# Attention plus FP4 feed-forward on one core: the second norm moved from GpSimd to VectorE, the first norm cut into pieces of two tiles, and every queue in a new order

## The chip, the cores and the metric

One core of one Trainium2 chip runs the kernel. The metric is the device time of one execution in microseconds, taken as the median over runs. The profiled execution is a separate one: it has a time of its own and a span, which goes from the first to the last recorded instruction.

## The reference

Input x is 1 x 2048 x 128 in float32 and is cut in 16 tiles of 128 rows. What is computed, without the softmax's usual wrapping:

```
x  = x + attention(layernorm(x))
x  = x + ffn(layernorm(x))

attention(x): q = x Wq' + bq;  k = x Wk' + bk;  v = x Wv' + bv
              s = q k'                              (2048 x 2048, one head of 128)
              t = 0.5 + 0.2 sigmoid(s) + 0.15 tanh(s) + 0.1 relu(s)
              softmax(t) v Wo' + bo
ffn(x):       h = silu(fp4(x) fp4(Wg)') * (fp4(x) fp4(Wu)')      (352 wide)
              fp4(h) fp4(Wd)'
fp4(a):       per block of 16: scale = max|a| / 6, each a / scale rounded to the
              nearest of 0, .5, 1, 1.5, 2, 3, 4, 6, sign kept, times scale
```

## The kernel before

Each of the five engines has one instruction stream, written out by hand (a few lines of it as a loop over j), and semaphores alone tie the streams together. A helper such as `theta(i, h)` stands for one or a few instructions on one engine: i is the tile of 128 rows (0 to 15), h the half of 1024 score columns, g a quarter of 512 columns, n a step of the quantization, b a PSUM bank, c a chunk of four tiles.

First part, the norm and the projections. SyncE loads x in four chunks of four tiles. VectorE takes `statistics(c)` (L721 to L726: four mean-and-variance pairs, then the epsilon). GpSimd raises the variance to the power of -1/2 (`inverse_deviations`, L276). Chunks 0 and 1 are normalized on VectorE (L732), chunks 2 and 3 on GpSimd (L282). TensorE transposes the tiles (L1150), ScalarE copies them out of PSUM (L445), TensorE makes k and q (`projection`, L1165), ScalarE writes a float16 high part (L455) and VectorE the float16 remainder (L739). TensorE first runs 13 products of the identity with itself (`idle_products`, L1289), whose results nobody reads. The FP4 form of the weights is made in this part too, on VectorE (`weight_scales`, L755 to L762), GpSimd (L292, L300 and others) and ScalarE.

Middle part. For each tile i: TensorE makes two halves of scores (`scores_half`, L1222, six products of 512 columns each); ScalarE takes tanh(s/2), tanh(s) and relu(s) of each half (L481, L484, L487); VectorE joins them (`tanh_sum` L790, `theta` L803, which also keeps the running maximum) and takes the maximum off (`below_maximum` L810, for the last tile four quarters L815); TensorE transposes a quarter at a time (L1229), ScalarE takes the exponential (L493), TensorE multiplies by the values (`values`, L1241), VectorE divides and adds the residual (L819, L824).

Second norm and feed-forward. VectorE takes mean and variance of the row tile (`statistics2` L829, `aggregate2` L833). GpSimd then does three things: adds the epsilon (`variance_eps2` L314), raises to -1/2 (`inverse_deviation` L318) and normalizes (`normalize2` L325). VectorE finds block maxima, scales and inverses (`row_maxima` L855, `row_scales` L863, `row_inverses` L869), GpSimd multiplies (`scaled_rows` L331), ScalarE takes magnitudes (L516), VectorE rounds (`round_up` L874, `round_off` L880), GpSimd multiplies back (`fp4_rows` L339), TensorE transposes (L1280), ScalarE copies (L526), TensorE makes gate and up (L1252, L1260), ScalarE a tanh (L499), VectorE h (`gate_tanh` L837, `times_up` L846), and in a later step, quantized beside the next rows, h goes through the down product (L1270) and is added to the residual (`result` L885) and stored by SyncE. Rows of tile i and the hidden values of tile i-2 share one step of quantization, apart from the last steps, where they are separate.

## Time and profile before

| | us |
|---|---|
| median of 3 runs (214.85 to 216.17) | 214.86 |
| the profiled execution, its own time | 215.69 |
| its span, first to last instruction | 213.9 |
| around the span | 1.8 |
| VectorE busy | 183.4 (86%) |
| TensorE busy, ends modelled | 197.2 (92%) |
| ScalarE busy | 161.2 (75%) |
| GpSimd busy | 88.2 (41%) |

Busy time is the sum of recorded instructions. A matrix product's end is modelled, so TensorE's busy share says less about how close it is to its own limit than the other engines' shares do. L numbers are lines of the kernel before. DVE is VectorE, ACT ScalarE, PE TensorE, PEld its weight loads, POOL GpSimd.

### The profile page before, as it was taken

Reading aid. Unit: us, or ns where it says so; the run is one execution under the profiler, and the core shown is the slowest. Engines: PE = TensorE matmul, PEld = TensorE weight load, DVE = VectorE, ACT = ScalarE, POOL = GpSimd, SP = SyncE. Lnnn points to the kernel's source line nnn. Section 1 sums busy time; section 2 is a strip of 40 time slices with the busy share of each in tenths; the row PEclk is TensorE's granted clock in tenths of the full one; section 3 lists DMA queues with packets and bytes.
Section 4 is the critical chain, followed back from the end, with each engine's and each line's share of the span. In section 5 each row is a group of like instructions: output and inputs, shape, how many; then the busy total and the mean of one; then the engine's idle time right before and its main releaser. Section 6 shows DMA issues by size and latency. Waiting matters only on the chain.

```text
span 213.9 us, 3951 instructions
## 1 busy us (share of the span) xinstructions
PE 197.2 (92%) x1338; PEld 157.0 (73%) x1338; DVE 183.4 (86%) x390; ACT 161.2 (75%) x240; POOL 88.2 (41%) x130
## 2 busy tenths in 40 slices
PE   7597789999999999999999999999999998987894
PEld 7444558776977777878778878777778887985784
DVE  1946999989899898989898989898999999949770
ACT  2136899999979979898989899769799987533320
POOL 1497630782373414141414141614241333376431
PEclk9759999999999999999999999999999999999999
DMA  5600000000000000000000000000000000000000
GB/s 149 200 9 0 2 3 0 0 5 0 0 0 5 0 0 5 12 0 15 0 14 3 12 0 15 2 12 0 15 0 12 5 8 5 2 15 10 26 15 25
DMA packets 4921, 3.21 MB, mean 15 GB/s; under 512 B 870, under 2 KB 4390, under 8 KB 4902
## 3 DMA queue, kind: packets, MB, share of 16 engines
q1 hardware_dynamic: 4326, 2.71, 4.4%
q10 hardware_dynamic: 576, 0.26, 0.4%
q8 instruction: 11, 0.18, 0.3%
q14 instruction: 8, 0.07, 0.1%
HBM read 1.92 MB, written 1.05 MB: 14 GB/s over the span
## 4 chain that ended last, share of the span: by engine, by line
DVE 42%; POOL 15%; issue 11%; PE 11%; ACT 2%; DVEq 0%; POOLq 0%; ACTq 0%
DVE th L790 11%; POOL qsrc L325 6%; DVE ub L803 6%; DVE ub L810 6%; POOL rs L318 4%; DVE qv L874 3%; POOL qv L331 2%; DVE qsrc L846 2%; PE ps L1241 2%; PE ps L1270 2%; DVE qsc L855 2%; PE ps L1222 2%; DVE ga L837 2%; POOL ve L314 2%; DVE st L829 1%
## 5 line engine op out<-in xcount | busy, mean ns | idle before, releaser
L1241 PEld LDWEIGHTS ps<-vo,probT 128*128 128x128 f32 x512 | 63.8, 192 | 5.8 <-ACT probT L493 0.6
L1241 PE MATMUL ps<-vo,probT 128*128 128x129 f32 x512 | 67.4, 276 | 0.6 <-ACT probT L493 0.6
L493 ACT ACTIVATE probT<-ps 128x512 f32<-128x512 f32 x64 | 38.4, 610 | 7.4 <-PE ps L1229 6.8
L1229 PE MATMUL ps<-ident,ub 128*128 128x128 f32 x256 | 37.9, 275 | 1.8 <-DVE ga L837 0.9
L790 DVE SCALAR_TENSOR_TENSOR th<-th 128x1024 f32<-128x1024 f32 x32 | 38.9, 1216 | 0.0
L481 ACT ACTIVATE th<-ps 128x1024 f32<-128x1024 f32 x32 | 33.0, 1031 | 4.3 <-PE ps L1222 4.1
L1229 PEld LDWEIGHTS ps<-ident,ub 128*128 128x128 f32 x256 | 29.6, 141 | 8.1 <-DVE ga L837 3.1
L339 POOL TENSOR_TENSOR qdst<-qv,qsc 128x480 f32<-128x480 f32 (+2 forms) x19 | 17.5, 923 | 42.4 <-DVE qv L880 42.4
L487 ACT ACTIVATE ps<-ps 128x1024 f32<-128x1024 f32 x32 | 33.6, 1050 | 0.0
L484 ACT ACTIVATE th<-ps 128x1024 f32<-128x1024 f32 x32 | 33.1, 1034 | 0.0
L331 POOL TENSOR_TENSOR qv<-qsrc,qsc 128x480 f32<-128x480 f32 (+2 forms) x19 | 16.7, 879 | 36.0 <-DVE qsc L869 36.0
L1222 PE MATMUL ps<-kT_hi,qT_hi 128*128 128x512 f16 x64 | 19.1, 380 | 3.6 <-DVE kT_lo L739 2.5
L803 DVE CUSTOM_DVE_ANT_0 ub<-ps,th,rmax 128x1024 f32<-128x1024 f32 x16 | 20.2, 1260 | 0.4
L803 DVE CUSTOM_DVE_ANT_0 ub<-ps,th 128x1024 f32<-128x1024 f32 x16 | 19.5, 1218 | 0.6 <-DVE th L790 0.2
L516 ACT ACTIVATE qm<-qv 128x480 f32<-128x480 f32 (+2 forms) x19 | 10.3, 541 | 12.8 <-POOL qv L331 12.8
L810 DVE TENSOR_SCALAR ub<-ub,rmax 128x2048 f32<-128x2048 f32 x15 | 19.3, 1286 | 0.1
L1222 PE MATMUL ps<-kT_hi,qT_lo 128*128 128x512 f16 x64 | 19.0, 379 | 0.0
L1222 PE MATMUL ps<-kT_lo,qT_hi 128*128 128x512 f16 x64 | 19.0, 379 | 0.0
L855 DVE TENSOR_REDUCE qsc<-qsrc 128x30 f32<-128x480 f32 (+2 forms) x19 | 10.9, 573 | 8.6 <-POOL qsrc L325 8.5
L526 ACT COPY ffT<-ps 128x512 f32<-128x512 f32 (+2 forms) x19 | 9.9, 520 | 9.5 <-PE ps L1280 7.0
L325 POOL TENSOR_SCALAR qsrc<-xbo,mv,rs 128x128 f32<-128x128 f32 x16 | 14.0, 874 | 1.6
L1252 PE MATMUL ps<-wguT,ffT 128*128 128x352 f32 x32 | 12.5, 472 | 2.3 <-ACT ffT L526 2.3
(94 smaller groups left out, 296.8 us busy)
## 6 DMA issues: line engine op xcount, KB each, us to landing
x_sb<-in_L_attn_x_dram SPq DMA_DIRECT2D x4, 256.0 KB, 5.5
out_dram<-xbo SPq DMA_DIRECT2D x16, 64.0 KB, 1.7
wgu_in<-in_L_ffn_w_gate_dram SPq DMA_DIRECT2D x1, 176.0 KB
wgu_in<-in_L_ffn_w_up_dram SPq DMA_DIRECT2D x1, 176.0 KB
wd_in<-in_L_ffn_w_down_dram SPq DMA_DIRECT2D x1, 176.0 KB, 6.3
w_in<-in_L_attn_Wk_dram ACTq DMA_DIRECT2D x1, 64.0 KB, 4.1
w_in<-in_L_attn_Wq_dram ACTq DMA_DIRECT2D x1, 64.0 KB, 4.8
w_in<-in_L_attn_Wo_dram ACTq DMA_DIRECT2D x1, 64.0 KB, 5.2
```

The lines of the kernel that those rows point to most:

```text
L325: nc.gpsimd.tensor_scalar(qsrc[:, n % 2, 0:D], xbo[:, i, :], mv2[:, 0:1], rs2[:, :], ALU.subtract, ALU.mult).then_inc(s_nm, 1)
L331: nc.gpsimd.tensor_tensor(blocks(qv[:, n % 2, c]), blocks(qsrc[:, n % 2, c]), over(scales_of(n)[:, 2, :]), ALU.mult).then_inc(s_v, 1)
L481: nc.scalar.activation(th1[:, i % 2, half(h)], scores[h], ACT.Tanh, scale=0.5)
L484: nc.scalar.activation(th2[:, i % 2, half(h)], scores[h], ACT.Tanh).then_inc(s_tanh[h], 1)
L487: nc.scalar.activation(scores[h], scores[h], ACT.Relu).then_inc(s_relu[h], 1)
L493: nc.scalar.activation(probT[:, i % 2, bank_cols(g)], ps[:, b, :], ACT.Exp, scale=0.1).then_inc(s_exp[g], 1)
L790: nc.vector.scalar_tensor_tensor(out=t, in0=th2[:, i % 2, half(h)], scalar=1.5, in1=t, op0=ALU.mult, op1=ALU.add).then_inc(s_sum[h], 1)
L803: nc.vector.tensor_tensor_reduce(out=ub[:, i % 2, half(h)], in0=scores[h], in1=th1[:, i % 2, half(h)], scale=1.0, scalar=start, op0=ALU.ad ...
L810: nc.vector.tensor_scalar(t, t, rmax[:, i % 2, 1:2], None, ALU.subtract).then_inc(s_below, 1)
L1222: ins = nc.tensor.matmul(scores[h][:, c], q[:, cols], k[:, kc], start=first, stop=last)
L1229: ins = nc.tensor.transpose(ps[:, b, (t % 4) * P:(t % 4 + 1) * P], ub[:, i % 2, t * P:(t + 1) * P], ident[:, :])
L1241: ins = nc.tensor.matmul(ps_pv, probT[:, i % 2, t * P:(t + 1) * P], vo[:, t, 0:VC], start=t == 0, stop=t == NT - 1)
```

## The change

What it does, by part:

- Second norm: adding the epsilon and normalizing go from GpSimd to VectorE; raising to -1/2 stays on GpSimd and gets one more wait, for the normalization of the tile before.
- First norm: statistics, power and transposes in pieces of two tiles (q = 2c + p) instead of four. Six pieces are normalized on VectorE; pieces 5 and 7 on ScalarE, for which VectorE makes a shift `nmr`. GpSimd normalizes none.
- Weight scales: the block maximum, the scales and the inverse become three helpers that are placed apart in VectorE's stream.
- 19 idle products at the start instead of 13, 9 more ahead of the first softmax transposes, and other counts near the end (3, 7, 9, 3, 2 for 7, 4, 2, 8, 2).
- TensorE, VectorE, ScalarE and GpSimd have their helpers in a new order throughout. SyncE's is the same.

The core of the diff; the reordered streams are cut to the repeated loops and to the places that the prediction names:

```
-            def variance_eps2(i):
-                pool.wait_ge(s_mv, i + 1)
-                nc.gpsimd.tensor_tensor(ve2[:, :], mv2[:, 1:2], eps_col[:, :], ALU.add).then_inc(s_ve, 1)
             def inverse_deviation(i):
                 pool.wait_ge(s_ve, i + 1)
+                wait(pool, s_nm, i)
                 nc.gpsimd.tensor_tensor(rs2[:, :], ve2[:, :], minus_half[:, 0:1], ALU.pow).then_inc(s_rs, 1)
-            def normalize2(i):
-                ...
-                nc.gpsimd.tensor_scalar(qsrc[:, n % 2, 0:D], xbo[:, i, :], mv2[:, 0:1], rs2[:, :],
-                                        ALU.subtract, ALU.mult).then_inc(s_nm, 1)
...
@@ GpSimd @@
-            for j in range(6, 11):
+            for j in range(6, 10):
                 fp4_rows(j - 4)
-                variance_eps2(j - 3)
-                inverse_deviation(j - 3)
-                normalize2(j - 3)
                 scaled_rows(j - 3)
+                inverse_deviation(j - 2)
...
@@ ScalarE @@
+            def normalize(c, p):
+                q = 2 * c + p
+                act.wait_ge(s_nmr, sum(z <= q for z in NORM_ACT))
+                for i in range(2 * q, 2 * q + 2):
+                    nc.scalar.activation(xn[:, i, :], x_sb[:, i, :], ACT.Identity, bias=nmr[:, i:i + 1],
+                                         scale=rstd1[:, i:i + 1]).then_inc(s_xn_act, 1)
...
@@ VectorE @@
+            def statistics(c, p):
+                q = 2 * c + p
+                dve.wait_ge(s_xin[c], 16)
+                (as before, over tiles 2q and 2q + 1)
+            def shift(c, p):
+                q = 2 * c + p
+                dve.wait_ge(s_rstd1, q + 1)
+                nc.vector.scalar_tensor_tensor(out=nmr[:, 2 * q:2 * q + 2], in0=mv1[:, 2 * q:2 * q + 2, 0], scalar=-1.0,
+                                               in1=rstd1[:, 2 * q:2 * q + 2], op0=ALU.mult, op1=ALU.mult).then_inc(s_nmr, 1)
+            def variance_eps2(i):
+                dve.wait_ge(s_mv, i + 1)
+                nc.vector.tensor_scalar(ve2[:, :], mv2[:, 1:2], EPS, None, ALU.add).then_inc(s_ve, 1)
+            def normalize2(i):
+                n = step_of_rows(i)
+                dve.wait_ge(s_rs, i + 1)
+                wait(dve, s_v, last_rows(n) + 1)
+                nc.vector.tensor_scalar(qsrc[:, n % 2, 0:D], xbo[:, i, :], mv2[:, 0:1], rs2[:, :],
+                                        ALU.subtract, ALU.mult).then_inc(s_nm, 1)
...
@@ VectorE, first part @@
+            statistics(0, 0) statistics(0, 1) normalize(0, 0) statistics(1, 0) normalize(0, 1) statistics(1, 1)
+            normalize(1, 0) statistics(2, 0) normalize(1, 1) statistics(2, 1) normalize(2, 0) statistics(3, 0)
+            shift(2, 1) statistics(3, 1) remainder("k", 0, 7) normalize(3, 0) shift(3, 1)
+            remainder("k", 1, 1) remainder("q", 0, 0) value_bias_columns() gate_up_maxima() down_maxima()
+            gate_up_scales() remainder("k", 2, 4) output_bias(7) down_scales() remainder("k", 3, 5)
+            down_inverses() tanh_sum(0, 0) gate_up_inverses() theta(0, 0) ...
@@ VectorE, the loop @@
+            for j in range(6, 10):
+                variance_eps2(j - 3)
+                round_off(j - 4)
+                if j >= 8:
+                    result(j - 8)
+                theta(j - 1, 1)
+                normalize2(j - 3)
+                below_maximum(j - 1)
+                row_maxima(j - 3)
+                tanh_sum(j, 0)
+                row_scales(j - 3)
+                theta(j, 0)
+                row_inverses(j - 3)
+                inverse_denominator(j - 2)
+                gate_tanh(j - 4)
+                residual(j - 2)
+                times_up(j - 4)
+                statistics2(j - 2)
+                tanh_sum(j, 1)
+                aggregate2(j - 2)
+                round_up(j - 3)
...
@@ VectorE, from the last tile's scores on @@
+            theta(15, 1) normalize2(13) below_maximum_quarter(15, 0) row_maxima(13) ... aggregate2(14)
+            variance_eps2(14) times_up(12) below_maximum_quarter(15, 3) round_up(13) normalize2(14)
+            round_off(13) row_maxima(14) ... times_up(13) variance_eps2(15) row_maxima(15) row_scales(15)
+            normalize2(15) row_inverses(15) result(10) row_maxima(16) ...
@@ TensorE @@
+            idle_products(19, 7)
+            row_transposes(0, 0, 4)
             weight_transposes(5)
+            row_transposes(0, 1, 4)
+            row_transposes(1, 0, 6)
+            projection("q", 0, 0)
+            row_transposes(1, 1, 6)
             projection("k", 0, 7)
...
+            scores_half(1, 0)
             value_rows(3, 5)
+            idle_products(9, 6)
+            transposes(0, 0, 4)
             scores_half(1, 1)
...
+            for j in range(6, 10):
+                values(j - 2, 0)
+                transposes(j - 2, 3, 5)
+                values(j - 2, 1)
+                ffn_transposes(j - 4, 4)
+                values(j - 2, 2)
+                scores_half(j, 1)
+                gate(j - 4)
+                values(j - 2, 3)
+                up(j - 4)
+                scores_half(j + 1, 0)
+                transposes(j - 1, 0, 4)
+                transposes(j - 1, 1, 5)
+                if j >= 7:
+                    down(j - 7)
+                transposes(j - 1, 2, 4)
```

## Rows read from the trace of the kernel before

**Rows 1.** One period of the middle: busy us (instructions) of PE, PEld, DVE, ACT, POOL; clock, DMA.
```profile
111.62:122.16 10.54, 10.43 (x76) 8.51 (x75) 9.86 (x20) 9.21 (x15) 3.56 (x5) 1.00 0.03 8
```

**Rows 2.** Timeline of one period, VectorE and GpSimd: start, us, engine, line.
```profile
103.34 1.21 DVE L790 SCALAR_TENSOR_TENSOR th<-th 128x1024 f32<-128x1024 f32 x1
...
104.99 0.56 POOL L318 TENSOR_TENSOR rs<-ve,minus_half 128x1 f32<-128x1 f32 x1
...
106.48 0.65 DVE L855 TENSOR_REDUCE qsc<-qsrc 128x30 f32<-128x480 f32 x1 [0.57 <-POOL qsrc L325]
...
112.22 0.65 DVE L880 SCALAR_TENSOR_TENSOR qv<-qm,qv 128x480 f32<-128x480 f32 x1
...
112.95 1.00 POOL L339 TENSOR_TENSOR qdst<-qv,qsc 128x480 f32<-128x480 f32 x1 [3.13 <-DVE qv L880]
...
113.88 1.21 DVE L790 SCALAR_TENSOR_TENSOR th<-th 128x1024 f32<-128x1024 f32 x1
```

**Rows 3.** Chain that ended last, TensorE's parts: start, length, line, products.
```profile
162.62 0.69 PE ps L1252 x2
163.32 0.89 PE ps L1241 x8
164.21 1.29 PE ps L1222 x6
...
166.40 0.67 PE ps L1270 x6
167.07 0.44 PE ps L1229 x4
...
203.19 0.59 PE ps L1260 x2
```

**Rows 4.** Waits of VectorE by line, whole span: us in total, times, longest.
```profile
DVE qsc L855 <- POOL qsrc L325: 8.5, 16, 1.2
...
DVE qT_lo L739 <- ACT qT_hi L455: 1.8, 1, 1.8
DVE kT_lo L739 <- ACT kT_hi L455: 1.5, 3, 1.0
DVE bo_rows L752 <- PE ps L1179: 1.2, 1, 1.2
```

**Rows 5.** The same view, 20 to 182.1 us alone.
```profile
DVE qsc L855 <- POOL qsrc L325: 7.0, 13, 0.7
```

**Rows 6.** Timeline of the first part, VectorE: the norm.
```profile
4.78 0.88 DVE L721 BATCH_NORM_STATS2 stats<-x_sb 128x6 f32<-128x128 f32 x4 [4.78 <-DMA x_sb<-in_L_attn_x_dram]
...
5.97 0.17 DVE L726 TENSOR_SCALAR mv<-mv 128x4 f32<-128x4 f32 x1
...
10.00 1.11 DVE L732 TENSOR_SCALAR xn<-x_sb,mv,rstd 128x128 f32<-128x128 f32 x4
```

**Rows 7.** TensorE's granted clock in the first part, columns as in rows 1.
```profile
7.00:8.00 1.00, 0.00 (x0) 0.00 (x0) 0.97 (x9) 0.00 (x0) 0.44 (x2) 1.00 0.31 70
...
14.00:15.00 1.00, 1.00 (x3) 0.36 (x2) 0.08 (x1) 0.04 (x1) 1.00 (x2) 0.50 0.00 0
```

**Rows 8.** Timeline of the first part: idle products, projections, weight scales beside GpSimd.
```profile
1.51 4.88 PE L1289 MATMUL ps<-ident 128*128 128x128 f32 x26 [1.51 <-POOL ident L266]
...
10.52 2.05 PE L1165 MATMUL ps<-xnT,wT 128*128 128x512 f32 x2 [0.77 <-ACT xnT L445]
...
18.83 0.19 DVE L758 TENSOR_SCALAR wgu_s<-wgu_s 88x64 f32<-88x64 f32 x1
...
19.55 1.02 PE L1165 MATMUL ps<-xnT,wT 128*128 128x512 f32 x2
...
22.64 1.37 DVE L758 TENSOR_SCALAR wd_s<-wd_s 128x22 f32<-128x22 f32 x1
22.70 2.10 POOL L287 TENSOR_TENSOR xbo<-x_sb,bo_rows 128x128 f32<-128x128 f32 x5
```

**Rows 9.** Timeline near the end: the block maxima of tile 14.
```profile
189.41 0.65 DVE L855 TENSOR_REDUCE qsc<-qsrc 128x30 f32<-128x480 f32 x1 [1.19 <-POOL qsrc L325]
```

More of the change, by code:

```diff
@@ L356, in _ @@
-            residual_row(7)
-            residual_row(8)
-            variance_eps2(0)
+            residual_row(5)
+            multiply_down()
+            for i in range(6, 11):
+                residual_row(i)
             inverse_deviation(0)
-            normalize2(0)
-            residual_row(9)
-            divide_down()
-            residual_row(10)
+            scaled_rows(0)
+            inverse_deviation(1)
+            fp4_rows(0)
             residual_row(11)
-            scaled_rows(0)
@@ L1000, in _ @@
-            inverse_denominator(9)
-            residual(9)
-            statistics2(9)
-            times_up(7)
-            aggregate2(9)
-            theta(11, 0)
+                round_up(j - 3)
+            variance_eps2(7)
+            round_off(6)
+            theta(9, 1)
+            normalize2(7)
+            below_maximum(9)
+            tanh_sum(10, 0)
+            row_maxima(7)
+            gate_tanh(6)
+            theta(10, 0)
+            inverse_denominator(8)
+            row_scales(7)
@@ new lines, in _ @@
+            residual(8)
+            row_inverses(7)
+            statistics2(8)
+            result(2)
+            aggregate2(8)
+            times_up(6)
+            variance_eps2(8)
+            tanh_sum(10, 1)
+            round_up(7)
+            normalize2(8)
+            round_off(7)
+            theta(10, 1)
+            row_maxima(8)
+            tanh_sum(11, 0)
+            row_scales(8)
+            below_maximum(10)
+            inverse_denominator(9)
+            row_inverses(8)
+            residual(9)
@@ L1006, in _ @@
+            gate_tanh(7)
+            statistics2(9)
+            result(3)
+            theta(11, 0)
+            aggregate2(9)
+            times_up(7)
+            variance_eps2(9)
+            tanh_sum(11, 1)
+            normalize2(9)
+            round_up(8)
+            result(4)
+            round_off(8)
+            theta(11, 1)
             row_maxima(9)
-            tanh_sum(11, 1)
+            below_maximum(11)
             row_scales(9)
+            tanh_sum(12, 0)
             row_inverses(9)
-            theta(11, 1)
@@ L1032, in _ @@
[L1032 to L1039 removed]
+            theta(13, 0)
+            inverse_denominator(11)
+            times_up(9)
+            residual(11)
+            round_up(10)
+            tanh_sum(13, 1)
+            round_off(10)
+            statistics2(11)
+            result(6)
+            aggregate2(11)
@@ L1051, in _ @@
[L1051 to L1066 removed]
+            residual(12)
+            gate_tanh(10)
@@ new lines, in _ @@
+            statistics2(12)
+            times_up(10)
+            aggregate2(12)
+            tanh_sum(14, 1)
+            round_up(11)
+            variance_eps2(12)
+            round_off(11)
+            theta(14, 1)
+            normalize2(12)
+            below_maximum(14)
+            row_maxima(12)
+            tanh_sum(15, 0)
+            row_scales(12)
+            gate_tanh(11)
+            row_inverses(12)
+            theta(15, 0)
+            inverse_denominator(13)
+            result(7)
```

770 lines of the change are left out of this document (378 added, 392 removed).

## The prediction

> **What bounds the kernel now.** I read four views, in this order. First the busy times of one period of the middle [rows 1]: of 10.54 us VectorE is busy 9.86, TensorE 10.43 and GpSimd 3.56. Two engines are close to full, so the question is which of them waits, and for what. Second the timeline of one period [rows 2]: the same `tanh_sum` starts at 103.34 and at 113.88, a period of 10.54 us, and in it VectorE stands still once for long, 0.57 us ahead of the block maxima (L855), until GpSimd has normalized the rows. All of the other gaps together are 10.54 - 9.86 - 0.57 = 0.11 us. So VectorE with that one wait sets the period. Third, TensorE's own limit, since its busy time is modelled: the chain that ended last gives the length of each group of products when they run back to back [rows 3]. Per tile: four value quarters at 0.89, two score halves at 1.29, five groups of transposes at 0.44 (four of the softmax, one of the feed-forward), down 0.67, gate 0.69, up 0.59. Sum 3.56 + 2.58 + 2.20 + 0.67 + 0.69 + 0.59 = 10.29 us. TensorE could go only 0.25 us a tile faster than it does. Fourth the waits of VectorE [rows 4, 5]: 8.5 us in 16 times for L855, 7.0 of them (13 times) before 182.1, and 1.8 + 1.5 + 1.2 = 4.5 us in the first part for the high parts of q and k and for the output bias. After 182 VectorE is not full and a chain through all engines sets the end.
>
> So the time has three stretches with different limits: the first part, until softmax work fills VectorE (about 25 us); the middle, limited by VectorE and nearly by TensorE; and the end, from about 182.
>
> **The middle.** Removed: the wait for GpSimd's normalization, 7.0 us in 13 tiles [rows 5]. Added: for 14 tiles (0 to 13) a normalization and an epsilon on VectorE. The normalization is L732's instruction on the same 128 x 128 shape; four take 1.11 us [rows 6], 0.28 each. The epsilon is L726's with one element for four, 0.17 alone [rows 6]; it could take less when it is queued behind other work, or more if it stands behind a result that it needs, so 0.05 to 0.3. I take 0.45 for the two together (ends 0.33 and 0.6), the 0.17 being the nearest row. 14 x 0.45 = 6.3 us, against 7.0: the move by itself buys 0.7 us. It trades a wait for work, and that is why so large an edit gives so little here. VectorE's period would be 10.54 - 0.57 + 0.45 = 10.42 us; TensorE's 10.29 is right behind.
>
> For this the power on GpSimd (0.56 us, L318 [rows 2]) has to hide. In the new loop `variance_eps2` is followed by `round_off` (0.65 [rows 2]) and a `theta`, which goes over the same 1024 columns as `tanh_sum` (1.21 [rows 2]), before `normalize2`, so 0.56 us and the crossings are covered; without the cover they would cost about 0.7 us a tile. GpSimd's queue has `scaled_rows`, then `inverse_deviation`, then `fp4_rows`, so the power is not behind the multiplication of its own step. The new wait of `inverse_deviation` on the tile before is long over by then.
>
> The new order can add waits that the old one hadn't. With TensorE at 10.29 in 10.42, a softmax transpose or score half that comes 0.1 late is no longer made up. The old order left 0.11 us a tile. I take another 0.03 us a tile (0.4 in all), ends 0 and 0.2 (2.8 us), because nothing in the trace shows the new order. The middle then gains 0.7 - 0.4 = 0.3 us, with ends -4.2 (14 x 0.6 = 8.4 of work, 2.8 of waits, against 7.0) and +2.4.
>
> **Contention.** Near 22.6 us VectorE's scale instruction on 22 elements takes 1.37 us, where the same line on 64 elements took 0.19 at 18.83; GpSimd was running additions at the time [rows 8]. `normalize2` is the same kind of instruction, so it could be held as well. In the new loop it comes after `round_off` and one `theta`. GpSimd's `fp4_rows` starts 0.08 us after `round_off` ends and takes 1.00 [rows 2], 1.08 in all; a `theta` of some 1.2 outlasts that by about 0.1, so GpSimd should be free just in time; nothing is added in the sum, and a failure is inside the 0.6 end while it is only partial.
>
> The Trainium skill (SBUF — State Buffer, Who interferes with whom) says that VectorE's `tensor_scalar` in its two-port mode and a GpSimd instruction exclude one another for the whole instruction, the first to start winning. The 1.37 us row agrees. By that rule a `normalize2` that meets an `fp4_rows` under way waits for all of its rest; it is the lockout in rival 2, and the sum leaves it out.
>
> **The first part.** VectorE's work grows. Statistics of four tiles take 4.78 to 6.14, 1.36 us, of which the four L721 are 0.88 [rows 6]. In twos the fixed part (the last result's latency and the epsilon) is paid twice: about 0.3 us more per chunk, 1.1 in four chunks. Four more tiles are normalized on VectorE, 1.1 us, and two shifts are made, 0.4. That is +2.6 us. Against it stand 4.5 us of waits [rows 4] and 1.2 us lost in the slow scale instruction (1.37 against 0.19) [rows 8], which in the new order is behind `output_bias`, so again at the moment when GpSimd begins the residual rows: I count half of it back. Room: 4.5 + 0.6 - 2.6 = 2.5 us.
>
> How much of it is used depends on TensorE's clock. The first projections, at 10.52, take 2.05 us for the pair, later ones 1.02 [rows 8]; the granted clock is 1.00 at 7 to 8 us and 0.50 at 14 to 15 [rows 7], that is 2.4 and 1.2 GHz. Before the fall TensorE had been idle from 6.39, when the 26 instructions of the 13 idle products were through [rows 8], and through all of 7 to 8 [rows 7]. Six more products are 12 more instructions; at 0.11 each, as the passes over 128 columns take in the middle (four in 0.44 [rows 3]), they last 1.3 us, to about 7.7, and the first row transposes (tiles 0 and 1, normalized by about 7.2 now: 4.78 + 0.82 of statistics, some 0.8 for the power, 0.6 of normalizing) follow at once. So the idle stretch nearly vanishes. If the clock stays, the projections q0, k0, k1 save 3 x 1.02 and the transposes some tenths, of which VectorE sees what its order lets through. Also GpSimd no longer normalizes tiles 8 to 15, so the last two chunks of k are ready sooner, and the scales of the down weights, from 22.64 on before [rows 8], no longer stand with 1.37 us ahead of the last k remainder. I take 2.2 us of the 2.5 with the clock up, 0.7 with it down; ends 0 and 3.5. The ScalarE normalizations (four times some 0.3 us) lie in its idle time. Moving `gate_up_inverses` and the rounding later moves work and doesn't remove it: VectorE is full after.
>
> **The end.** Three waits for the normalization after 182 are 8.5 - 7.0 = 1.5 us [rows 4, 5], the largest 1.19 [rows 9]. VectorE does two tiles itself, 2 x 0.45 = 0.9. Gain 0.6 us; ends -0.3 and 1.2. The three idle products ahead of `gate(14)` take 6 x 0.11 = 0.7 us, at a place where TensorE waits for the copy of its transposes; the others are only moved. The last chain (times_up 15, maxima, multiply, round, multiply, transposes, down, result, store) is the same instructions in the same order: 0.
>
> **Sum.** 0.3 + 2.2 + 0.6 = 3.1 us. The profiled execution would go from 215.69 to 212.6, its span from 213.9 to 210.8. The profiled run is 0.83 above the median of the runs shown, so the median goes from 214.86 to 211.8, 1.4% faster.
>
> **Rivals.**
> 1. The clock falls anyway, or the first part's gain stays on ScalarE and TensorE. For it: between 7.7 and 12 us TensorE has only short groups with gaps between them, and at 14 to 15 it was at 1.2 GHz although busy throughout [rows 7]. Then 0.7 in place of 2.2: 213.3, and 213.6 with the middle at no gain. Chance 0.27.
> 2. The wait comes back in another place (slower). VectorE and TensorE are both full, and VectorE still crosses to GpSimd for the power and to TensorE and ScalarE for everything else. If the new order leaves as long a wait per tile as the old one had, 0.57, while the 0.45 of work is there too, the period is 10.54 + 0.45 = 10.99 and 14 tiles lose 6.3 us: with 2.8 gained at the ends, 214.86 + 3.5 = 218.4. A lockout of `normalize2` by `fp4_rows` is the same in size if it costs half of the 1.00 us. It decides from this point: with w of waits a tile the period is 9.86 + 0.45 + w, which is the old 10.54 at w = 0.23; the 2.8 us of the ends pay for 0.20 a tile more, so above w = 0.43 the kernel is slower. For it: only 0.1 us lies between the end of `fp4_rows` and `normalize2`. Against it: the loop puts two long instructions between each crossing. Chance 0.14.
> 3. The waits of the middle go as well. If the 0.11 goes and VectorE's additions are at their cheap end, 0.33, the period is limited by TensorE's 10.29, 0.25 below; 14 tiles gain 3.5 us by that, and the ends 2.8: 208.6. For it: the loop has fewer crossings in which a short VectorE instruction waits on its own result. Against it: two engines have never both been full in this trace. Chance 0.15.
> 4. The change doesn't do what it says: the wait is gone from L855 but no time with it, since VectorE's added work takes its place to the last tenth, and the first part is as long as before. 214.5 or so; it is in the first rival's share.
>
> The forecast itself has 0.44.
>
> **How the numbers follow.** A change under 1% can't be told from none in this kernel; its runs differ by 0.6%. Faster by over 1% means under 212.7: the forecast (0.44, of which 0.4 below that line) and rival 3 (0.15) give 0.56. Rival 1 and the forecast's rest give 0.31 within 1%, and rival 2 leaves 0.13 over 217.0, 1% above. The range holds the forecast, rival 1 and most of rival 3, and reaches part of the way to rival 2: 208.3 to 216.2.
>
> **What would show it.** VectorE's period in the middle at 10.4 to 10.5 with no wait at L855's counterpart and `normalize2` at 0.3; the waits on GpSimd gone from 8.5 to under 1; granted clock 1.00 from 7 to 15 us, the first projections at 1.02; the slow scale instruction of 22.64 at 0.2 to 0.8, and VectorE's first `theta` about 2 us earlier than before; the time from the last tile's first `below_maximum_quarter` to the end shorter by 0.6. Wrong would be: `normalize2` at 0.6 or over (lockout), a period over 10.7, a clock of 0.50 from 9 to 15, or new waits of VectorE on relu or on the value products.

## The result, and the profile after

The kernel after takes 207.74 us (median; 207.56 to 207.89), the kernel before 214.86: ratio 0.9655, 95% interval 0.9617 to 0.9694. That is 7.1 us or 3.3% faster, where 3.1 us were forecast. The sign was right, the size was not: the time lies below the range.

The profiled execution of after takes 207.56 us, with a span of 205.7. Three marks divide each trace: the first `theta`, the last tile's first `below_maximum_quarter`, and the start of the last `result`.

| | first theta at | from there to the quarter | from there to the last result |
|---|---|---|---|
| before, us | 26.46 | 155.57 | 29.51 |
| after, us | 22.45 | 152.32 | 28.59 |
| gain | 4.01 | 3.25 | 0.92 |
| forecast | 2.2 | 0.3 | 0.6 |

The gains of this table add up to 8.2 us, and the medians differ by 7.1: the profiled execution of before was 0.83 us above its median, with a low clock in its first part (see below).

**The middle.** Two periods of the loop, each from one `theta(i, 0)` to the next, to be set against [rows 1] (same columns: busy us of PE, PEld, DVE, ACT, POOL, then the clock):

```profile
95.55:105.75 10.20, 10.20 (x76) 8.39 (x75) 10.05 (x22) 9.12 (x13) 2.93 (x3) 1.00 0.03 7
85.41:95.55 10.14, 10.14 (x76) 8.33 (x75) 10.06 (x22) 9.12 (x13) 2.93 (x3) 1.00 0.04 9
```

The period has gone from 10.54 to 10.20, and TensorE's busy time fills it. That alone doesn't show that TensorE sets the period, as its ends are modelled; experiment 5 tests it. VectorE has two more instructions (22 for 20) and only 0.20 us more busy time (10.05 for 9.86).

The tiles outside the loop are not all like this: from one `theta(i, 0)` to the next it is 8.17 to 11.23 us before and 7.95 to 11.60 after. So here is the whole stretch from the first `theta` to the quarter, before and after, same columns:

```profile
26.46:182.03 155.57, 151.51 (x1067) 120.94 (x1066) 146.42 (x274) 138.60 (x200) 58.56 (x82) 1.00 0.02 5
22.45:174.77 152.32, 151.23 (x1084) 122.46 (x1083) 148.81 (x302) 139.15 (x201) 50.22 (x60) 1.00 0.02 5
```

VectorE's busy time (the third pair) grows by 2.4 us for 28 more instructions, and the time in which it is idle falls by 5.6, from 155.57 - 146.42 = 9.15 to 152.32 - 148.81 = 3.51. The difference is the gain of 3.25. VectorE's timeline of one period shows how so little work is added (start, length, line):

```profile
86.56 0.34 DVE L902 RECIPROCAL qsc<-qsc 128x30 f32<-128x30 f32 x1
86.93 0.17 DVE L840 RECIPROCAL rden<-ps 128x1 f32<-128x1 f32 x1
87.02 0.50 DVE L870 SCALAR_TENSOR_TENSOR ga<-tg,ps 128x352 f32<-128x352 f32 x1
...
90.09 0.15 DVE L858 TENSOR_SCALAR ve<-mv 128x1 f32<-128x1 f32 x1
90.21 0.66 DVE L913 SCALAR_TENSOR_TENSOR qv<-qm,qv 128x480 f32<-128x480 f32 x1
...
92.18 0.34 DVE L865 TENSOR_SCALAR qsrc<-xbo,mv,rs 128x128 f32<-128x128 f32 x1
92.44 1.28 DVE L831 TENSOR_SCALAR ub<-ub,rmax 128x2048 f32<-128x2048 f32 x1
93.64 0.64 DVE L888 TENSOR_REDUCE qsc<-qsrc 128x30 f32<-128x480 f32 x1
94.20 1.21 DVE L811 SCALAR_TENSOR_TENSOR th<-th 128x1024 f32<-128x1024 f32 x1
```

What an instruction costs is the distance to the start of the next one, which is less than its length where the next doesn't need its result: 0.26 us for the normalization (92.18 to 92.44) and 0.12 for the epsilon (90.09 to 90.21). That is 0.38 a tile.

GpSimd in the same period (last column: idle time before, and what ended it):

```profile
86.97 1.00 POOL L324 TENSOR_TENSOR qv<-qsrc,qsc 128x480 f32<-128x480 f32 x1 [4.84 <-DVE qsc L902]
90.31 0.96 POOL L319 TENSOR_TENSOR rs<-ve,minus_half 128x1 f32<-128x1 f32 x1 [2.34 <-DVE ve L858]
91.24 1.00 POOL L332 TENSOR_TENSOR qdst<-qv,qsc 128x480 f32<-128x480 f32 x1
```

The power (L319) takes 0.96 us beside VectorE's `round_off`, where it took 0.56 beside a `theta` [rows 2]; it is still over before `normalize2` needs it. VectorE's waits after its first `theta`, until 175 us, show one for GpSimd, against 7.0 us in 13 times before [rows 5]:

```profile
DVE th L811 <- ACT th L465: 0.8, 2, 0.6
DVE qsrc L865 <- POOL rs L319: 0.4, 1, 0.4
```

The chain that ended last was mostly on VectorE and GpSimd before (first line); now it is 77% TensorE (second line), and in the loop it stays on it:

```profile
DVE 42%; POOL 15%; issue 11%; PE 11%; ACT 2%; DVEq 0%; POOLq 0%; ACTq 0%
PE 77%; DVE 9%; issue 4%; ACT 3%; POOL 3%; DMA 2%; POOLq 0%; DVEq 0%; ACTq 0%
...
86.00 0.89 PE ps L1334 x8
86.90 0.59 PE ps L1353 x2
87.49 1.29 PE ps L1315 x6
88.78 0.87 PE ps L1322 x8
89.66 0.67 PE ps L1363 x6
...
95.62 0.59 PE ps L1345 x2
...
97.69 1.29 PE ps L1315 x6
```

The same score half is at 87.49 and 97.69, 10.20 us apart. The sum by which the prediction had TensorE's limit at 10.29 [rows 3] has one term that changes: the gate products are 0.59, not 0.69. It gives 10.19. The 0.69 was read from a late group; in the loop of before the gate products start at 109.11 and the next ones at 109.70, 0.59 as well.

**The first part.** The timeline of after, against [rows 6] and [rows 8]:

```profile
6.35 0.60 DVE L736 TENSOR_SCALAR xn<-x_sb,mv,rstd 128x128 f32<-128x128 f32 x2
...
9.92 1.02 PE L1258 MATMUL ps<-xnT,wT 128*128 128x512 f32 x2
```

The first rows are normalized at 6.35. The first projection is at 9.92 and takes 1.02 us at a granted clock of 1.00, where before it took 2.05 at 10.52 [rows 8], at 0.50 (1.2 GHz), which that profile has from 9 to 15 us. The low clock belongs to that execution and not to the kernel. Two profiles of the old first part have 1.00 (2.4 GHz) from 8 to 15 us: with 19 idle products the first `theta` is at 25.42, with 13 and the second norm on VectorE at 25.14. The fall can come elsewhere too: one profile below ("first part and norm") has 0.50 from 23 to 25 us, and that execution took 215.14, 0.92 above its median.

### The profile page after: what moved, and what is told of

Its sections match the earlier page's. It is cut to its first block, busy times and chain, and to the rows that moved or that the text cites. A ratio compares the mean times of both kernels' runs of the same rounds, so it can differ in the third digit from the quotient of the medians.

```text
span 205.7 us, 4039 instructions
## 1 busy us (share of the span) xinstructions
PE 196.6 (96%) x1370; PEld 158.6 (77%) x1370; DVE 187.4 (91%) x432; ACT 162.5 (79%) x244; POOL 70.1 (34%) x93
## 4 chain that ended last, share of the span: by engine, by line
PE 77%; DVE 9%; issue 4%; ACT 3%; POOL 3%; DMA 2%; POOLq 0%; DVEq 0%; ACTq 0%
PE ps L1334 26%; PE ps L1315 19%; PE ps L1322 13%; PE ps L1363 4%; PE ps L1345 4%; PE ps L1353 3%; PE ps L1373 3%; DMA x_sb<-in_L_attn_x_dram 2%; PE ps L1258 2%; POOL qv L324 1%; DVE xn L736 1%; POOL qdst L332 1%; DVE stats L718 1%; PE ps L1279 1%; DVE qv L907 1%
## 5 line engine op out<-in xcount | busy, mean ns | idle before, releaser
L474 ACT ACTIVATE probT<-ps 128x512 f32<-128x512 f32 x64 | 37.6, 608 | 6.6 <-PE ps L1322 6.4
L1322 PE MATMUL ps<-ident,ub 128*128 128x128 f32 x256 | 36.5, 273 | 1.0 <-DVE ub L831 0.7
L319 POOL TENSOR_TENSOR rs<-ve,minus_half 128x1 f32<-128x1 f32 x16 | 13.4, 837 | 23.0 <-DVE ve L858 23.0
L1382 PE MATMUL ps<-ident 128*128 128x128 f32 x104 | 14.7, 301 | 1.5 <-POOL ident L275 1.5
L1382 PEld LDWEIGHTS ps<-ident 128*128 128x128 f32 x104 | 14.1, 216 | 1.7 <-POOL ident L275 1.5
```

Source lines behind the costliest of these rows:

```text
L474: nc.scalar.activation(probT[:, i % 2, bank_cols(g)], ps[:, b, :], ACT.Exp, scale=0.1).then_inc(s_exp[g], 1)
L1322: ins = nc.tensor.transpose(ps[:, b, (t % 4) * P:(t % 4 + 1) * P], ub[:, i % 2, t * P:(t + 1) * P], ident[:, :])
L1382: nc.tensor.matmul(ps[:, b, 0:P], ident[:, :], ident[:, :], start=True, stop=True)
```

## The experiments

Medians in us; the ratio is that to the kernel before, with its 95% interval. "Theta", "middle" and "end" are the three stretches of the first table, from one profile each.

| kernel | median | ratio | theta | middle | end |
|---|---|---|---|---|---|
| before, 19 idle products | 214.88 | 0.9999 (0.9986 to 1.0013) | 25.42 | 155.58 | 29.51 |
| before, norm on VectorE | 214.96 | 1.0006 (0.9997 to 1.0015) | 25.14 | 155.40 | 29.96 |
| before, scales early | 213.80 | 0.9945 (0.9921 to 0.9969) | 24.56 | 155.69 | 29.55 |
| first part alone | 213.67 | 0.9953 (0.9936 to 0.9970) | 24.30 | 155.69 | 29.53 |
| first part and norm | 214.22 | 0.9965 (0.9943 to 0.9987) | 24.09 | 156.92 | 29.99 |
| after, 13 idle products | 207.83 | 0.9689 (0.9663 to 0.9715) | 22.68 | 152.32 | 28.58 |
| after, no 9 products | 207.69 | 0.9671 (0.9633 to 0.9708) | 22.61 | 152.31 | 28.58 |
| after, norm on GpSimd | 211.50 | 0.9849 (0.9835 to 0.9864) | 22.40 | 155.74 | 29.01 |
| same, norm behind fp4_rows | 213.73 | 0.9955 (0.9938 to 0.9972) | 22.49 | 157.89 | 29.01 |
| after, more TensorE work | 210.60 | 0.9807 (0.9793 to 0.9822) | 22.79 | 155.09 | 28.58 |
| after, more VectorE work | 208.80 | 0.9725 (0.9711 to 0.9740) | 22.40 | 153.30 | 28.73 |
| after, all together | 215.97 | 1.0042 (1.0029 to 1.0054) | 22.44 | 160.88 | 28.38 |
| after, statistics together | 208.54 | 0.9699 (0.9669 to 0.9729) | 22.56 | 153.34 | 28.42 |
| after, scales together | 211.49 | 0.9831 (0.9805 to 0.9857) | 22.40 | 156.07 | 28.58 |
| after, scales late | 208.18 | 0.9679 (0.9654 to 0.9704) | 22.55 | 152.87 | 28.57 |
| after, GpSimd delayed | 212.22 | 0.9877 (0.9861 to 0.9894) | 22.78 | 156.86 | 28.55 |

The middle of "first part and norm", 156.92, holds the low clock from 23 to 25 us: its first period is 9.49 us, against 8.37 in "first part alone". Its median is not affected.

**1. The idle products.** In the kernel before, and the reverse in the kernel after:

```
-            idle_products(13, 7)
+            idle_products(19, 7)
```

> The kernel before with 19 idle products at the start in place of 13, nothing else. Theory A (the clock alone is worth little, because the last k columns wait for GpSimd's normalization of tiles 12 to 15, not for TensorE): granted clock 1.00 from 8 to 15 us, the first theta earlier by 0 to 0.5 us than 26.5, time 214.4 to 214.9. Rival B (the clock is what the first part gained): first theta earlier by 1.5 us or more, time 213.4 or less.

> The changed kernel with 13 idle products at the start in place of 19. If the six products hold the clock: 0.50 granted from about 8.5 to 15 us, first theta later by 1 to 3 us than 22.4, time 208.7 to 210.7. Rival (the two-tile pieces keep TensorE busy enough without them): clock 1.00 throughout, time 207.7.

Nothing in either: 214.88 for 214.86, 207.83 for 207.74. The clock is at 1.00 with 13 as well as with 19. The first `theta` is 1.0 us earlier than in the profile of before, more than the 0.5 that theory A allowed, and the median doesn't move: that 1.0 us belonged to the profiled execution. The nine ahead of the first softmax transposes do nothing either (207.69):

```
-            idle_products(9, 6)
```

> The kernel after without the nine idle products ahead of the first softmax transposes. Theory (TensorE is waiting there for VectorE's first below_maximum anyway, and its clock stays up without them): 207.6 to 207.9, no difference. Rival (they take TensorE time in the way of the second score half): 0.3 to 0.8 faster. Second rival (the clock falls in the gap they fill): 0.5 to 1.5 slower, with a granted clock of 0.50 in a stretch behind 24 us.

**2. The move alone.** The kernel before with epsilon and normalization on VectorE, the rest in the old order:

```
@@ GpSimd @@
-                variance_eps2(j - 3)
                 inverse_deviation(j - 3)
-                normalize2(j - 3)
@@ VectorE @@
                 aggregate2(i)
+                variance_eps2(i)
 ...
+                normalize2(i)
                 row_maxima(i)
```

> The kernel before with the second norm's epsilon and normalization on VectorE, in the old order (epsilon right behind aggregate2, normalization right ahead of row_maxima). Theory A (the move alone trades a wait of 0.57 us a tile for 0.37 us of work, and VectorE stays the bound): period 10.3 to 10.4, time 212 to 213. Rival B (the move is enough to bring the middle to TensorE's own limit): period 10.2, time 210.5 or less. Rival C (it stands in VectorE's way): 214.9 or more.

The move by itself gives nothing: 214.96, where rival C had it. The loop's period is 10.40, where the prediction had summed 10.42, but the tiles before the loop got longer and the end too (29.96 for 29.51). VectorE's waits are nearly gone (155.40 - 152.61 = 2.79 us idle), but work has taken their place:

```profile
25.14:180.54 155.40, 152.35 (x1069) 121.10 (x1068) 152.61 (x301) 138.95 (x200) 44.89 (x54) 1.00 0.02 5
```

VectorE's busy time in the middle is 6.2 us over that of before, as the prediction had summed (6.3), and 3.8 over that of after for the same instructions. In VectorE's timeline the normalization is followed by the instruction that needs it:

```profile
104.92 0.34 DVE L810 TENSOR_SCALAR qsrc<-xbo,mv,rs 128x128 f32<-128x128 f32 x1
105.30 0.65 DVE L833 TENSOR_REDUCE qsc<-qsrc 128x30 f32<-128x480 f32 x1
105.98 0.18 DVE L841 TENSOR_SCALAR qsc<-qsc 128x30 f32<-128x30 f32 x1
106.08 1.22 DVE L756 SCALAR_TENSOR_TENSOR th<-th 128x1024 f32<-128x1024 f32 x1
```

It costs 0.38 here and 0.26 in after, the maxima 0.68 here and 0.56 there.

**3. The order alone.** The kernel after with the norm back on GpSimd, ahead of `fp4_rows`:

```
@@ GpSimd @@
                 scaled_rows(j - 3)
+                variance_eps2(j - 2)
                 inverse_deviation(j - 2)
+                normalize2(j - 2)
@@ VectorE @@
-                variance_eps2(j - 3)
 ...
-                normalize2(j - 3)
```

> The changed kernel with the second norm's epsilon and normalization back on GpSimd, ahead of fp4_rows, everything else as changed. Theory A (the new order hides GpSimd's norm as well, TensorE is the bound, so where the norm runs doesn't matter): period 10.2, time 207.5 to 208.5. Rival B (the move to VectorE is needed): VectorE waits again for GpSimd at the block maxima, period 10.5 or more, time 211 or more.

211.50, so in the new order the move is worth 3.8 us. GpSimd's timeline in the loop, and VectorE's `below_maximum` at the same time:

```profile
92.76 0.80 POOL L330 TENSOR_SCALAR qsrc<-xbo,mv,rs 128x128 f32<-128x128 f32 x1
93.53 1.00 POOL L344 TENSOR_TENSOR qdst<-qv,qsc 128x480 f32<-128x480 f32 x1
...
93.68 1.94 DVE L869 TENSOR_SCALAR ub<-ub,rmax 128x2048 f32<-128x2048 f32 x1
```

And its list of waits (us in all, times, longest):

```profile
PE ps L1373 <- POOL qdst L344: 3.0, 8, 0.7
```

The normalization on GpSimd pushes `fp4_rows` back by 0.8 us, and now it is TensorE that waits, 3.0 us in 8 times. GpSimd's work now also meets VectorE's `below_maximum`, which takes 1.94 us for 1.28; in five tiles it takes 1.93 to 2.13, and over all 15 tiles it takes 4.1 us more than in after. So there are two candidates for the 3.8 us, and no run separates them. With the norm behind `fp4_rows` it is VectorE's turn, and the time is 213.73:

> The changed kernel with the second norm on GpSimd again, and in the middle GpSimd's queue in the old way: fp4_rows first, the three norm steps behind it. The run with the norm ahead of fp4_rows gave 211.5, TensorE waiting 3.0 us for fp4_rows. Theory A (on GpSimd the norm has no good place in the new order: behind fp4_rows it is late for the block maxima, and below_maximum holds it back as well): TensorE's wait gone, VectorE's wait for GpSimd back at 0.5 us a tile or more, time 211 or more. Rival B (only its place was wrong, the move to VectorE isn't needed): 208.5 or less.

```profile
DVE qsc L914 <- POOL qsrc L330: 10.7, 11, 1.6
```

**4. The first part.** The first part of after (pieces of two, 19 products, split weight scales) with the rest as before:

> The first part of the changed kernel (two-tile pieces, ScalarE's share of the norm, no normalization on GpSimd, 19 idle products, the new order up to the first theta and the fourth group of value rows), then the kernel before: second norm on GpSimd, old order. The first theta came at 22.45 us in the changed kernel and at 25.42 in the kernel before when its clock did not fall. Theory A (what the first part gains stays gained, since VectorE is full afterwards): first theta at 22.4 to 22.7, time 211.6 to 212.4. Rival B (the old middle takes it back in waits for the rows or the weights): time 213.5 or more.

213.67, a gain of 1.2 (rival B's range), not the 3 that the first `theta` of after promises. It is at 24.30: the slow scale instruction is back, beside GpSimd's multiplications of the gate and up weights, which in after come only from 23.02 on (two GpSimd rows, then VectorE's):

```profile
19.26 1.06 POOL L297 TENSOR_TENSOR wgu_q<-wgu_in,wgu_s 88x512 f32<-88x512 f32 x1 [4.39 <-DVE wgu_s L791]
...
20.69 1.05 POOL L297 TENSOR_TENSOR wgu_q<-wgu_in,wgu_s 88x512 f32<-88x512 f32 x1
...
19.87 1.94 DVE L784 TENSOR_SCALAR wd_s<-wd_s 128x22 f32<-128x22 f32 x1
21.72 0.49 DVE L786 TENSOR_SCALAR wd_s<-wd_s 128x22 f32<-128x22 f32 x1
```

It starts at 19.87 and ends at 21.81, just after the second of these (21.74). GpSimd instructions that started after it went ahead of it.

The kernel before with that one helper moved into VectorE's wait:

```
+            down_scales()
             output_bias(7)
             remainder("k", 2, 4)
-            down_scales()
```

> The kernel before with one helper moved in VectorE's queue: the scales of the down weights ahead of the output bias, so they fall into its wait of 1.2 us and before GpSimd starts on the residual rows. Theory (the slow scale instruction of 22.64 is held by GpSimd's additions, and the wait is free room): the two scale instructions take 0.2 us each for 1.37 and 0.49, the first theta comes 1.5 to 2.2 us earlier, and about 1 to 1.5 us arrives at the end, 213.4 to 213.8. Rival (GpSimd's rows just move and hold another instruction, or the gain waits on the last k copy): 214.5 to 214.9.

213.80: moving one helper gives 1.1 us (the first `theta` is 0.6 to 0.9 us earlier than at a high clock before, less than the 1.5 to 2.2 expected), about as much as the whole new first part in the old order. The scale instruction takes 0.18; the row additions now meet `tanh_sum` instead:

```profile
17.43 0.18 DVE L758 TENSOR_SCALAR wd_s<-wd_s 128x22 f32<-128x22 f32 x1
...
22.04 3.09 POOL L287 TENSOR_TENSOR xbo<-x_sb,bo_rows 128x128 f32<-128x128 f32 x5
...
22.84 1.57 DVE L790 SCALAR_TENSOR_TENSOR th<-th 128x1024 f32<-128x1024 f32 x1
```

First part and move together, the rest in the old order:

> The first part of the kernel after (pieces of two tiles, split weight scales, 19 idle products) and the second norm on VectorE, with the rest of every queue in the old order. The first part alone gave 1.2 us and the move alone gave nothing in the old order. Theory (the move only pays in the new order): the two add up to 213.6 to 213.8, and the period of the middle stays 10.40. Rival (the first part is what kept the move from paying, for instance through GpSimd's leftover rows of the first part standing ahead of the powers): 211 to 212.

214.22, between the two ranges: no faster than the first part alone. So about 6 of the 7.1 us (213.67 to 207.74) come only with the new order of the rest, and the move is needed for 3.8 of them.

**5. What is full.** One more product of 512 columns per tile on TensorE (3.4 us in all), or one more statistics instruction per tile on VectorE (3.2 us), in the kernel after:

```
                 if h == 0:
+                    nc.tensor.matmul(scores[0][:, 0:BANK], qT_hi[:, cols], kT_hi[:, 0:BANK], start=True, stop=True)
```

> The changed kernel with one more product of 512 float16 columns ahead of each first score half, overwritten by the real one: 16 x 0.215 = 3.4 us more on TensorE and nothing else. Theory T (TensorE sets the middle): 210.7 to 211.3. Theory V (VectorE sets it, TensorE has slack): under 208.7. Both full: between, near T.

```
                 normalize2(i)
+                nc.vector.bn_stats(spare[:, 0:6], x_sb[:, i, :])
```

> The changed kernel with one more bn_stats of 128 columns on VectorE behind each second normalization, its result unused: 16 x 0.20 = 3.2 us more on VectorE. Theory V (VectorE sets the middle): 210.5 to 211.0. Theory T (TensorE alone sets it): 207.7 to 208.5. If both are full, each dose costs nearly its whole length.

TensorE's 3.4 us cost 2.9 (210.60), VectorE's 3.2 cost 1.1 (208.80); both are 0.1 to 0.3 us outside the range of theory T, which is the nearest. One period of the loop in each, TensorE's extra work first, to be set against the 10.20 of after:

```profile
97.25:107.67 10.42, 10.42 (x77) 8.50 (x76) 10.20 (x21) 9.12 (x13) 2.94 (x3) 1.00 0.02 7
95.77:105.97 10.20, 10.20 (x75) 8.40 (x74) 10.16 (x23) 9.11 (x14) 2.93 (x3) 1.00 0.02 7
```

The product lengthens the period by its whole length (0.22), the statistics instruction by nothing. So TensorE sets the loop of the kernel after; the 1.1 us of VectorE's extra work arise in the other tiles, where VectorE counts too.

**6. Why the order counts.** In the kernel after, VectorE's queue for tiles 0 to 12 changed in four ways, the other queues as they are. In the loop, in words: all together (`below_maximum`, then `normalize2`, `row_maxima`, `row_scales`, `row_inverses` in one go, and `aggregate2` right behind `statistics2`); only the statistics together; only the scales and inverses together behind the maxima; and the scales late, right ahead of the inverses. The third is

```
                 row_maxima(j - 3)
+                row_scales(j - 3)
+                row_inverses(j - 3)
                 tanh_sum(j, 0)
-                row_scales(j - 3)
                 theta(j, 0)
-                row_inverses(j - 3)
```

> The kernel after, with VectorE's short dependent instructions of the second norm standing back to back, as the old order has them: from tile 0 to tile 12 the block maxima, the scales and the inverses right behind the normalization, and the mean and variance right behind the statistics; below_maximum comes ahead of the group where it was directly behind. The other three queues are those of the kernel after. Theory (the mixing is what makes the additions cheap, 0.37 us a tile for 0.45 or more, and the scales' wait for the maxima free): about 0.3 us of VectorE time a tile more, 4 us in all, of which a third gets through, as it did with the extra statistics (1.06 of 3.2): 209.0 to 209.5. Rival (only the order in which big pieces of work reach TensorE matters): 207.7 to 208.0. Were it 211 or more, the mixing would be nearly the whole of what the new order gives.

> The kernel after with one thing back to back: the mean and variance right behind the statistics, tiles 0 to 12. It exposes one result latency of about 0.1 us a tile and moves no other step by more than the 0.1 us of that instruction. Theory A (what cost 8.2 us in the kernel with all groups together was the latency of dependent instructions): 0.1 us x 13 = 1.3, of which a third to all: 208.2 to 209.0. Theory B (it was what GpSimd runs beside): 207.7 to 207.9.

> The kernel after with the scales and the inverses right behind the block maxima, where those are, tiles 0 to 12; the statistics stay mixed. GpSimd's scaled_rows is then released just as tanh_sum starts on VectorE. Theory B: scaled_rows takes 1.5 to 1.9 us in place of 1.00, fp4_rows is late for TensorE, and most of the 8.2 us is here: 211 to 216. Theory A (latencies: 0.35 us a tile on VectorE, a third to all of it): 209.2 to 212.0, with scaled_rows at 1.0. A third, C (most of the 8.2 us came from moving below_maximum and the normalization against each other): under 209.5.

> The kernel after with the scales moved down to right ahead of the inverses, tiles 0 to 12, so that the inverses have to wait for their result (about 0.1 us a tile) but scaled_rows on GpSimd is released where it was, beside instructions of VectorE that read PSUM. Theory B: 207.8 to 208.4, scaled_rows at 1.0. Theory A: 208.2 to 209.2. Against the kernel with the scales and inverses together it tells the place of the release from the latency: B wants them 3 us or more apart, A under 2.

All together costs 8.2 us (215.97), more than the whole change gains and far more than the 1 to 2 us expected. One latency exposed costs 0.8 (statistics, in theory A's range) or 0.4 (scales late, in theory B's). The scales together cost 3.8 (211.49, where both theories had room). Their difference to the scales late is 3.3 us, with the same instructions on VectorE. GpSimd's `scaled_rows` in after stands above. Here it is with the scales together, and then with the scales late, each behind the block maxima of its step:

```profile
84.88 0.64 DVE L888 TENSOR_REDUCE qsc<-qsrc 128x30 f32<-128x480 f32 x1
...
86.19 1.85 POOL L324 TENSOR_TENSOR qv<-qsrc,qsc 128x480 f32<-128x480 f32 x1 [2.51 <-DVE qsc L902]
```

```profile
83.58 0.64 DVE L888 TENSOR_REDUCE qsc<-qsrc 128x30 f32<-128x480 f32 x1
...
87.31 1.01 POOL L324 TENSOR_TENSOR qv<-qsrc,qsc 128x480 f32<-128x480 f32 x1 [4.94 <-DVE qsc L902]
```

With the scales together it is released as `tanh_sum` starts on VectorE (86.03, 1.16 long), and takes 1.85 for 1.00. `tanh_sum` reads two SBUF operands. In after it is released beside `gate_tanh`, which reads one of its two from PSUM. The Trainium skill (SBUF — State Buffer, Who interferes with whom) has a VectorE instruction with two SBUF inputs contend with a GpSimd instruction that reads SBUF, the first issued holding the other. The trace agrees: 86.19 to the end of `tanh_sum` at 87.19 is 1.00, and `scaled_rows` takes 0.85 more than it does by itself.

But the held `scaled_rows` is not late, as it is released earlier. It ends 3.16 us after the start of the block maxima (84.88 to 88.04), with the scales late 4.74 after (83.58 to 88.32). ScalarE, which takes it next, waits for it nowhere before 175 us with the scales together, and 2.8 us in 6 times with the scales late. So theory B's path (`fp4_rows` late for TensorE) is not what costs. VectorE is: its busy time in the middle is 152.06 us with the scales together and 148.84 late, and its idle time is 4.0 in both. Of these 3.2 us, 1.7 are in `tanh_sum` and `below_maximum`, three of which take 2.0 us where GpSimd began first; the rest is near 13 times 0.11, the result that the scales now wait for (they start 0.67 behind the maxima, where the next instruction starts 0.56 behind them with the scales late). In the loop the period is only 0.12 us longer (10.29 for 10.17); most of the cost lies in the other tiles. TensorE's waits name VectorE; with the scales late the first of these is 0.2 us in one wait:

```profile
PEld ps L1315 <- DVE rmax L824: 3.9, 7, 1.3
PEld ps L1322 <- DVE ga L870: 2.2, 2, 1.1
```

What a late GpSimd costs is another question, and for it GpSimd alone was delayed, by a useless fill:

```
             def scaled_rows(n):
                 pool.wait_ge(s_inv, n + 1)
+                if n < 13:
+                    wait(pool, s_spare, n)
+                    nc.gpsimd.memset(spare[:, :], 0.0).then_inc(s_spare, 1)
```

> The kernel after with a useless fill of a spare buffer (128 x 1024, an estimated 0.8 to 1 us from the fills of the first part) on GpSimd ahead of scaled_rows, for steps 0 to 12; it makes scaled_rows' result as late as in the kernel with the scales together, or later, and leaves VectorE's queue as it is. Theory B (the late end of scaled_rows is what cost 3.7 us there): 210.5 to 212. Rival D (what cost was where the scales and inverses stand, 0.6 us of short work ahead of the tanh_sum and below_maximum that TensorE waits for): 207.7 to 208.6.

212.22: 0.95 us a tile on an engine that is idle for two thirds of the time costs 4.5 us. This result is late, unlike the one with the scales together, so the run says what lateness costs, and not what cost 3.8 us there; rival D stays possible for that. Theory B's range ended at 212. The timeline of GpSimd and VectorE:

```profile
88.31 0.95 POOL L327 MEMSET spare<- 128x1024 f32 x1 [4.65 <-DVE qsc L907]
89.22 1.00 POOL L329 TENSOR_TENSOR qv<-qsrc,qsc 128x480 f32<-128x480 f32 x1
...
89.56 1.74 DVE L816 SCALAR_TENSOR_TENSOR th<-th 128x1024 f32<-128x1024 f32 x1
```

And the list of waits:

```profile
ACT qm L502 <- POOL qv L329: 10.4, 9, 1.6
```

Two effects are in it: ScalarE waits 10.4 us for the scaled rows, with the exponentials and copies of TensorE's results queued behind, and `tanh_sum` takes 1.74 for 1.21, now held in its turn by the `scaled_rows` that began first (3.0 us more over all 32 than in after). The period is 10.55, what it was before the change.

So it is shown that the order of VectorE's short instructions alone moves the time by up to 8.2 us, that one exposed result costs 0.4 to 0.8, and that a late GpSimd result costs much. Not separated are, in the 3.3 us between scales together and late, the holding of VectorE's instructions, the exposed result and the place of the short work. How the 4.5 us divide between the late result and the held `tanh_sum` stays open. So do 3.6 of the 8.2 us of "all together" (8.2 less 0.8 and 3.8), which come on top when normalization and maxima stand together too; its profile has TensorE waiting for the running maximum that `theta` leaves (4.7 us) and for `fp4_rows` (4.1 us), but no run took that part alone. None of the versions is faster than the kernel after; the one without the nine products is equal to it.

## Why the prediction was wrong

- **The bound.** "VectorE with that one wait sets the period", with TensorE's limit at 10.29 right behind: the rows of before fit that. In after VectorE is at 10.05 of 10.20, and the two extra-work runs show that TensorE is the bound in the loop. Its limit was mis-sized by 0.1 through the gate's 0.69, a row from outside the loop.
- **The middle, the step that failed.** It is the term of added work, 14 x 0.45 = 6.3 us. The forecast was 7.0 of waits removed, 6.3 of work and 0.4 of new waits added: +0.3; it was +3.25. Measured on VectorE over the middle: idle time down by 5.6 (6.6 net forecast), busy time up by 2.4 (6.3 forecast). So the waits gave 1.0 less than forecast, and the work cost 3.9 less. In the old order the same move did add 6.2 us of busy time, and gave nothing. The new order makes the two additions themselves a little cheaper (0.38 for 0.45 a tile) and above all the instructions that were there before. Two things do this: other work stands between an instruction and the one that needs its result, and fewer meet GpSimd's. Putting the groups together again (experiment 6) brings VectorE's busy time to 155.48; how much is due to each is not shown. The prediction priced the additions and let the rest of VectorE's work stand; its range for the middle, -4.2 to +2.4, has no term for old work that gets shorter, and so ends below +3.25.
- **Rival 3** (the waits go as well, TensorE limits, 208.6) is nearest to what happened, with a chance of 0.15: its 3.5 us for the middle against 3.25 measured. "Two engines have never both been full in this trace" was no evidence against it: it only said that this order leaves a gap on one of them.
- **Rival 2** (the wait comes back) happened in neither place. The power grew to 0.96 from 0.56 and stayed hidden, as `round_off` and `theta` cover it. With other orders waits do come back: 213.73 with the norm on GpSimd behind `fp4_rows`, 215.97 with the groups together.
- **The first part**: +2.2 forecast, +4.0 between the two profiles, of which 1.0 is the clock of the one profiled execution; 3.0 against the 25.42 of the run with 19 products. The 1.5 us for "the clock up" rested on a feature of one execution, and the six products did nothing to the median. What gained instead was partly forecast at half: the slow scale instruction is gone in whole (1.37 to 0.17), as GpSimd's additions come later. Of the 3.0, the runs put 1.1 in the first part by itself; the other 1.9 come with the rest of the new order, and the slow scale instruction (1.94 and then 0.49 without it, 0.17 each with it) is the part that the rows show.
- **Contention.** The prediction took the 1.37 us row of the scale instruction for agreement with the rule it cites. That the instruction is held, the row shows; that the first to start wins, it does not. VectorE's instruction starts at 22.64 and lasts to 24.01, a GpSimd instruction under way ends at 22.74, and the additions, which start at 22.70, hold it all the same [rows 8], as in the 19.87 row of experiment 4. Here the measurement decides.
- **The end**: +0.6 forecast, +0.92 measured. Right in kind: VectorE has no wait for a normalization after 175 us, where there were 1.5 us [rows 4, 5]. With the norm back on GpSimd in the new order the end is 29.01, so 0.42 of the 0.92 need the move; no run takes the rest apart.
- **The signs named**: no wait at the counterpart of L855, `normalize2` at 0.34, the clock at 1.00, the slow instruction at 0.17, `theta` earlier by more than 2: all came or were passed. The period was to be 10.4 to 10.5 and is 10.20; that is the sign that was missed.

## What to carry to other kernels

Moving work from a lightly loaded engine to a full one can pay, but its price depends on what stands next to it: here the same move gave nothing in one order and 3.8 us in another. When a queue is reordered, price the work that was already there as well as what is added: VectorE's instructions took 152.6 us in the old order and 148.8 in the new. An engine's low busy share says nothing about the cost of delaying it when it sits in a loop between full engines: 0.95 us a tile on GpSimd, a third busy, cost 4.5 us. Take a clock or a wait into a sum only if it is seen in more than one execution.

## What was not expected of the hardware

- GpSimd's instructions and VectorE's hold each other in both directions. Power on 128 x 1: 0.56 beside a `theta`, 0.96 beside `round_off`; `scaled_rows` 1.00 and 1.85 beside `tanh_sum`; `tanh_sum` 1.21 and 1.74 beside a `scaled_rows` that was first; `below_maximum` 1.28 and 1.94 beside an `fp4_rows` that was first; the scale instruction on 22 elements 0.18 and 1.94 beside GpSimd's instructions at 19.26, 20.28 and 20.69, two of which started after it.
- A short VectorE instruction costs 0.09 to 0.12 us where its result isn't needed next (epsilon 0.12), and a normalization of 128 x 128 costs 0.26, and 0.38 when the instruction that reads it follows.
- TensorE's clock can fall in one execution and not in others: 0.50 at 14 to 15 us in the profiled execution of before [rows 7], 1.00 in that of the kernel with the same first part and the norm moved. In another kernel's profile it fell to 0.50 from 23 to 25 us; five of its seven executions took 214.1 to 214.3 us, the profiled one 215.14.
